# Expert tiles of 256 rows with streamed gate/up weights, and a reordered attention unit

**Profiler page.** One profiled execution on the slowest core, in us unless ns is written; L12 is line 12 of the kernel. 1 busy time (PEld: TensorE's weight loads), 2 busy tenths in 40 slices (PEclk: granted clock), 3 DMA queues, 4 the chain that ended last, 5 costly groups with the idle time before them and its releaser, 6 DMA issues.

```text
span 1929.1 us, 34416 instructions
## 1 busy us (share of the span) xinstructions
PE 1687.0 (87%) x10133; PEld 938.3 (49%) x10133; DVE 1462.9 (76%) x4709; ACT 1045.6 (54%) x2307; POOL 894.5 (46%) x886
## 2 busy tenths in 40 slices
PE   4434299999999989989999999999999998998797
PEld 3434156666675644444444444444444444443266
DVE  5655133333345699999999999999999998999766
ACT  1110033333333367767777777777777776776552
POOL 2766600000023056666666566566566566565300
PEclk9555599999999999999999999999999998999999
DMA  5766433333235235434434434434434434443389
GB/s 173 268 254 242 143 98 109 107 108 95 88 87 108 76 81 88 73 70 86 82 64 102 82 63 105 78 61 100 82 64 100 81 65 92 74 79 73 109 284 350
DMA packets 191740, 218.91 MB, mean 113 GB/s; under 512 B 60568, under 2 KB 154011, under 8 KB 189517
## 3 DMA queue, kind: packets, MB, share of 16 engines
q1 hardware_dynamic: 178892, 182.68, 40.2%
q0 software_dynamic: 12672, 34.10, 5.4%
HBM read 95.70 MB, written 76.69 MB: 89 GB/s over the span
## 4 chain that ended last, share of the span: by engine, by line
PE 61%; DVE 15%; DMA 5%; SPq 3%; issue 2%; ACT 2%; DVEq 0%
PE c_ps L1012 11%; PE c_ps L930 11%; PE c_ps L951 10%; PE c_ps L964 9%; PE c_ps L912 6%; DVE c_ps L1181 6%; PE c_ps L1030 6%; DVE c_ps L1151 4%; DMA at_qst<-c_mpart 3%; PE c_ps L1080 2%; SPq L762 2%; PE c_ps L920 2%; PE c_ps L1004 1%; PE c_ps L1022 1%; ACT at_prob L1293 1%
## 5 line engine op out<-in xcount | busy, mean ns | idle before, releaser
L1293 ACT ACTIVATE at_prob<-c_ps 128x512 f32<-128x512 f32 (+2 forms) x1248 | 655.2, 568 | 284.9 <-DVE c_ps L1181 255.3
L1181 DVE TENSOR_TENSOR c_ps<-c_ps,att_bias 128x240 f32<-128x240 f32 (+2 forms) x896 | 376.4, 439 | 43.9 <-PE c_ps L951 43.9
L1151 DVE CUSTOM_DVE_ANT_1 c_ps<-c_ps,att_biasT 128x512 f32<-128x512 f32 x600 | 404.0, 700 | 0.5 <-PE c_ps L930 0.5
L951 PE MATMUL c_ps<-at_qst,at_kst 99*128 99x512 bf16 (+3 forms) x1152 | 323.2, 335 | 48.0 <-DMA at_qst<-c_mpart 41.8
L964 PE MATMUL c_ps<-at_prob,c_vst 128*32 128x512 f32 (+3 forms) x3072 | 321.2, 497 | 4.8 <-ACT at_prob L1293 3.0
L930 PE MATMUL c_ps<-at_kst,at_qst 96*128 96x512 bf16 (+3 forms) x1152 | 308.2, 330 | 1.8 <-ACT c_rest L1276 0.8
L1012 PE MATMUL c_ps<-ffn_wgu,ffn_xT 128*128 x544 | 258.7, 598 | 3.2 <-ACT ffn_xT L1334 2.6
L1400 POOL TENSOR_TENSOR c_ra<-c_qkf,att_cos 128x512 f32<-128x512 f32 x64 | 81.5, 1274 | 377.3 <-ACT c_qkf L1267 377.1
L1207 DVE SCALAR_TENSOR_TENSOR ffn_th<-ffn_th,c_ps 128x256 f32<-128x256 f32 x136 | 57.3, 421 | 254.8 <-ACT ffn_th L1340 254.8
L1156 DVE TENSOR_REDUCE c_mp<-c_ps 128x1 f32<-128x512 f32 (+3 forms) x352 | 222.4, 632 | 0.0
L951 PEld LDWEIGHTS c_ps<-at_qst,at_kst 99*128 99x128 bf16 x1152 | 99.4, 98 | 240.7 <-ACT at_prob L1293 85.5
(11 more groups left out here) (146 smaller groups left out, 2444.6 us busy)
## 6 DMA issues: line engine op xcount, KB each, us to landing
at_qst<-c_part SPq DMA_DIRECT2D x144, 128.0 KB, 3.9
at_kst<-c_part SPq DMA_DIRECT2D x144, 128.0 KB, 4.9
ffn_x<-queue_x SPq DMA_DIRECT2D x136, 128.0 KB, 2.0
tiles_y<-ffn_y SPq DMA_DIRECT2D x136, 128.0 KB, 1.7
at_xb<-in_x SPq DMA_DIRECT2D x8, 1024.0 KB, 6.2
xT<-a_xT SPq DMA_DIRECT2D x8, 1024.0 KB, 11.9
att_xT<-xT SPq DMA_DIRECT2D x8, 1024.0 KB, 5.5
gate<-at_z SPq DMA_DIRECT2D x32, 256.0 KB
```

The lines of the kernel that those rows point to most:

```text
L951: ins = M.matmul(st_ps[:, at:at + e - c], kst[j][0:KROWS + MROWS, h, kt * P:(kt + 1) * P], qst[j][0:KROWS + MROWS, h, kt * P + c:kt * P + ...
L1151: ins = V.tensor_tensor_reduce(out=scores, in0=scores, in1=table, scale=1.0, scalar=LOWEST, op0=ALU.add, op1=ALU.max, accum_out=out[:, h, ...
L1181: V.tensor_tensor(near, near, bias[:, j * G + h:j * G + h + per, 0:w], ALU.add).then_inc(biased, 1)
L1293: nc.scalar.activation(prob[:, at:at + per, c:e], bank(u, "piece", q)[:, 0:per * (e - c)].rearrange("p (h k) -> p h k", h=per), ACT.Exp).t ...
```

**Old kernel.**

| what | value |
|---|---|
| time, median of 3 runs | 1932.14 us (1930.03 to 1934.01) |
| the profiled execution | 1930.91 us, of which the span is 1929.1 us |
| busy share of the span | TensorE 87%, VectorE 76%, ScalarE 54%, GpSimd 46% |
| routing stage, until the engines pass into the next stage | 0 to 223 us |
| expert stage, first transposes to last down matmul | 226 to 679 us |
| after it: attention, then the output stage | 679 to 1929 us |
| mean DMA throughput | 113 GB/s, 218.91 MB moved |

**Task.**

```python
xn = layernorm(x)                                # no scale or shift
q, k, v = heads_split(xn @ Wq), heads_split(xn @ Wk), heads_split(xn @ Wv)
q, k = rope(q), rope(k)
scores = einsum(q, k) / sqrt(16) + rel_emb[bucket(i - j)]     # 32 distance buckets
attn = softmax(where(causal, scores, -1e9))
s = (attn @ v) @ Wo
probs = softmax(xn @ router_weight.T)            # 8 experts
top_v, top_i = top_k(probs, 2); top_v /= top_v.sum(-1)
for e in range(8):
    gate, up = split(xn @ gate_up_proj[e].T)     # 256 + 256 columns
    acc += combine[e][:, None] * ((silu(gate) * up) @ down_proj[e].T)
out = x + s * silu(acc)
```

**Patch.** It does four things. Expert tiles have R = 256 rows instead of 128, and at most 71 of them run instead of 136. Their gate/up product comes out transposed (the weights are the stationary operand, the tokens the moving one), so the hidden rows need no transposes; the gate and up weights of a tile (512 KB) are loaded from DRAM for each tile into one of three buffers, where before all eight experts' weights were loaded once during routing. The first routing block of 1024 tokens becomes two of 512, and x is loaded ahead of the constants. The padding of the queues is written by SyncE with direct DMAs of 256 rows, while GpSimd only scatters. UNIT and MAXI have another order of the same steps.

```diff
+R = 2 * P
-NX = 2 * B * S // P + E
+NX = (2 * B * S + E * (R - 1)) // R
 # routing
+BLOCKS = [(0, 0, T // 2), (0, T // 2, T // 2)] + [(b, 0, T) for b in range(1, B)]
+            load(0)
             for dst, name in (constants):
                 sp.dma_start(dst[:], cst[name]).then_inc(cst_loaded, 16)
-            load(0, 0)
-            load(1, 1)
+            load(1)
...
-                sp.dma_start(ffn["wgu"][:, bass.ds(blk, 1)], cst["wgu"][:, bass.ds(blk, 1)]).then_inc(ffn["loaded"], 16)
...
+            sp.wait_ge(pad_ready, 1)
+            for e in range(E):
+                row = nc.sync.value_load(padi[0:1, e:e + 1], min_val=0, max_val=DUMMY - R)
+                sp.dma_start(xs[bass.ds(row, R), :].rearrange("(c p) d -> p c d", p=P),
+                             zero[:].unsqueeze(1).to_broadcast([P, R // P, D])).then_inc(pad_done, 16)
...
-            pool.wait_ge(pad_ready, 1)
-            for e in range(E):
-                nc.gpsimd.indirect_dma_start(
-                    xs[:, :], bass.IndirectOffsetOnAxis(ap=padi[:, e:e + 1], axis=0),
-                    zero[:], None, bounds_check=NROW - 1, oob_is_err=False).then_inc(pad_done, 16)
 # attention
-MAXI = [max_items()[n] for n in (0, 5, 4, 3, 2, 1, 15, 19, 7, ...)]
+MAXI = [max_items()[n] for n in (0, 29, 15, 20, 11, 1, 10, 7, 35, ...)]
-UNIT = ('mmmL s sm sm sB sm s sm s '
-        'sNmmt smm svm smt sm smmv spmm smx '
-        'sm sm sv smm smv sp sm smmxm '
-        'sm smv smvg sm smmxm sm svm sv '
-        'sm s s sv sTx s svv ')
+UNIT = ('mmmL sm s sm sBN sm s s sm '
+        'smm s smm s smvmmtmm sv smmm sxm '
+        'smv s s smmmv sm s s spm '
+        'smvtm smvm smp smmx smm smvm sgm sv '
+        'sxT s sv s sx s svv ')
 # experts, SyncE
-U = 4
+U = 3
-TAIL = 36
+TAIL = 18
+            def load_weights(t):
+                if t >= U:
+                    sp.wait_ge(fgu_psum, 2 * (t - U) + 2)
+                e = nc.sync.value_load(tab[0:1, 1, t:t + 1], min_val=0, max_val=E - 1)
+                sp.dma_start(wgu[:, t % U], cst["wgu"][:, bass.ds(e, 1)].rearrange("p o k n -> p (o k) n")
+                             ).then_inc(wgu_loaded[t % U], 16)
 # experts, TensorE: each tile is two halves f = 0, 1
-                    ins = M.matmul(gu_ps[:, j % 2, :], fxT[:, j % 2, k, :],
-                                   wgu[:, bass.ds(e, 1), k, :].rearrange("p o n -> p (o n)"),
-                                   start=(k == 0), stop=(k == KD - 1))
+                for c in range(2):
+                    for k in range(KD):
+                        at = c * F + f * P
+                        ins = M.matmul(gu_ps[:, f, c * R:(c + 1) * R], wgu[:, t % U, k, at:at + P],
+                                       fxT[:, t % 2, k, :], start=(k == 0), stop=(k == KD - 1))
-            def transpose_h(t, j): ...
+            def half(t, f):
+                if f == 0:
+                    if t == TB:
+                        pe.wait_ge(att["loaded"], 16 * (4 + 2 * H))
+                    if t < NX - 1:
+                        transpose_x(t + 1)
+                    now[0], now[1] = now[1], expert(t)
+                gate_up(t, f)
+                if t >= 1:
+                    down(t - 1, f, now[0])
 # experts, ScalarE
-            def copy_h(t, j): ...
```

More of the change, by code:

```diff
@@ L44 @@
 WB = P + DMAX - 1
-QCAP = B * S
-NX = 2 * B * S // P + E
+R = 2 * P
+QCAP = B * S + R
+NX = (2 * B * S + E * (R - 1)) // R
 DUMMY = E * QCAP
-NROW = DUMMY + E * P
+NROW = DUMMY + E * R
 QTERM = (0, 0, 0, 1, 1, 2)
@@ L156, in phase_a, with past_tiles @@
         CST = 16 * 7
[L158 to L166, removed]
+        BLOCKS = [(0, 0, T // 2), (0, T // 2, T // 2)] + [(b, 0, T) for b in range(1, B)]
+        NBLK = len(BLOCKS)
+        TILE0 = [sum(nt for _, _, nt in BLOCKS[:k]) for k in range(NBLK)]
+        def past_tiles(k):
+            return sum(nt for _, _, nt in BLOCKS[k % 2:k:2])
         block = ctx.enter_context(nc.Block())
@@ L171, in _, with load, store @@
         def _(sp):
-            for dst, name in ((wr, "wr"), (ident, "ident"), (lowerf, "lower"),
+            def load(k):
+                b, t0, nt = BLOCKS[k]
+                rows = slice(b * S + t0 * P, b * S + (t0 + nt) * P)
+                sp.dma_start(xb[:, k % 2, 0:nt], x[rows, :].rearrange("(t p) d -> p t d", p=P)
+                             ).then_inc(x_loaded[k % 2], 16)
+            def store(k):
+                b, t0, nt = BLOCKS[k]
+                j = k % 2
+                sp.wait_ge(xT_ready, (TILE0[k] + nt) // 2)
+                sp.dma_start(xT_dram[b, :, :, t0 * P:(t0 + nt) * P], xT[:, j, :, 0:nt * P]).then_inc(xT_stored[j], 16)
+                sp.wait_ge(slot_ready, k + 1)
+                sp.dma_start(slots_dram[b].rearrange("p (c t) -> p c t", c=2)[:, :, t0:t0 + nt],
+                             slot[:, j].rearrange("p (c t) -> p c t", c=2)[:, :, 0:nt]).then_inc(slot_stored[j], 16)
+                sp.dma_start(dl_dram[b, :, t0:t0 + nt], dl[:, j, 0:nt]).then_inc(slot_stored[j], 16)
+            load(0)
+            for dst, name in ((ident, "ident"), (wr, "wr"), (lowerf, "lower"),
                               (rev, "rev"), (eoff, "eoff"), (fone, "fone")):
@@ L207, in for_later @@
                              ).then_inc(f_stored, 16)
             sp.wait_ge(f_stored, 16)
[L210 to L216, removed]
-            for j in range(2):
[L218 to L222, removed]
+            for k in range(NBLK):
+                if k + 2 < NBLK:
+                    sp.wait_ge(xn_ready, TILE0[k + 1])
+                    load(k + 2)
+                store(k)
+                if k >= 1:
+                    for_later(k - 1)
@@ L228, in _ @@
             nc.gpsimd.memset(zero[:], 0.0).then_inc(zero_ready, 1)
-            nc.gpsimd.iota(pcol[:], [[0, 1]], channel_multiplier=1,
-                           allow_small_or_imprecise_dtypes=True).then_inc(iota_ready, 1)
             nc.gpsimd.iota(tnum[:], [[1, NX]], channel_multiplier=0,
                            allow_small_or_imprecise_dtypes=True).then_inc(iota_ready, 1)
-            def scatter(blk, j):
-                pool.wait_ge(xn_ready, blk * T + T)
-                pool.wait_ge(slot_ready, blk + 1)
+            for k, (_, _, nt) in enumerate(BLOCKS):
+                pool.wait_ge(xn_ready, TILE0[k] + nt)
+                pool.wait_ge(slot_ready, k + 1)
@@ L237, in scatter @@
                 pool.sem_inc(ppassed, 1)
                 for c in range(2):
-                    for t in range(T):
+                    for t in range(nt):
                         nc.gpsimd.indirect_dma_start(
[L241 to L246, removed]
@@ L254, in _, with root @@
             for j in range(2):
-                pool.wait_ge(scattered[j], 16 * NT)
-            pool.wait_ge(pad_done, 16 * E)
+                pool.wait_ge(scattered[j], 32 * sum(nt for _, _, nt in BLOCKS[j::2]))
         @block.scalar
         def _(act):
-            def root(blk):
-                act.wait_ge(var_ready, blk + 1)
-                nc.scalar.activation(sd[:], var[:], ACT.Sqrt).then_inc(sd_ready, 1)
+            def root(k):
+                act.wait_ge(var_ready, k + 1)
+                nt = BLOCKS[k][2]
+                nc.scalar.activation(sd[:, 0:nt], var[:, 0:nt], ACT.Sqrt).then_inc(sd_ready, 1)
@@ L264, in _ @@
             root(0)
[L266 to L272, removed]
+            for k, (_, _, nt) in enumerate(BLOCKS):
+                if k >= 2:
+                    act.wait_ge(xT_stored[k % 2], (k // 2) * 16)
+                for c in range(nt // 2):
+                    act.wait_ge(xnT_psum, TILE0[k] // 2 + c + 1)
+                    nc.scalar.copy(xT[:, k % 2, :, c * 256:(c + 1) * 256],
@@ L273, in block_ @@
                                    ps[:, c % 2, :].rearrange("p (k s) -> p k s", k=KD)
                                    ).then_inc(xT_ready, 1)
-                    if c == 2 and not last:
-                        root(blk + 1)
-            pairs(act, block_)
+                    if c == nt // 2 - 2 and k + 1 < NBLK:
+                        root(k + 1)
         @block.vector
@@ L301, in norms @@
[L301 to L305, removed]
+            def norms(k):
+                j, nt = k % 2, BLOCKS[k][2]
+                v.wait_ge(x_loaded[j], (k // 2) * 16 + 16)
+                for t in range(nt):
                     V.bn_stats(stats[:, t, :], xb[:, j, t, :]).then_inc(dve, 1)
                     n[0] += 1
-                v.wait_ge(dve, base[0] + n[0])
+                v.wait_ge(dve, n[0])
@@ new lines, in norms @@
+                V.tensor_scalar(var[:, 0:nt], mv[:, j, 0:nt, 1], EPS, None, ALU.add).then_inc(var_ready, 1)
+                v.wait_ge(var_ready, k + 1)
+                v.wait_ge(sd_ready, k + 1)
+                seq(V.reciprocal(r0[:], sd[:]) if nt == T else V.reciprocal(r0[:, 0:nt], sd[:, 0:nt]))
+                seq(V.tensor_tensor(r1[:, 0:nt], r0[:, 0:nt], r0[:, 0:nt], ALU.mult))
```

(231 more changed lines are left out.)

232 lines of the change are left out of this document (86 added, 146 removed).

**Forecast.** The prediction took routing as bound by GpSimd, the expert stage by TensorE, and attention by nearly full VectorE and TensorE. It summed 1932 - 18 - 13 - 2 - 2 = 1897 us, with 1873 to 1920 us in 8 of 10 cases.

**Outcome.** The kernel now needs 3.4% more time.

The changed kernel takes 1998.18 us (median of 4 runs, 1993.91 to 2007.15), against 1933.08 us before in the same comparison: the ratio is 1.0341, with a 95% interval of 1.0299 to 1.0382. It is 3.4% slower. The profiled execution after is the longest of its four, 2007.15 us, with a span of 2005.3 us; the medians lie 65.1 us apart.

What follows compares the result with a forecast made beforehand.

Steps and rivals of the forecast that it cites:

- Attention does the same work in another order: Attention: VectorE busy 194.47 and TensorE 189.48 of 200 us, so an order wins at most 5.5 of 200; taken as -2 us.
- The strongest way to the other side: Attention: both full engines wait 1.2 us more in each of 32 units, 38 us, ending at 1935 us; slower overall 0.10.
- Expert stage: Experts on TensorE: 71 tiles of 5.60 us, 398 us, against 136 of 3.02, 411 us: -13 us.
- bridged loads: Expert stage: larger tiles also bridge the initial loads, -2 us.
- Routing: Routing on GpSimd: eight padding calls leave the path, 10 us, and the first scatter counts 8 us sooner: -18 us.

**Why the prediction was wrong.**

The forecast was 1897 us, faster; measured were 1998 us, slower by 3.4%. The main cause is one step of the attention unit. A unit works through 39 pieces (blocks of scores), and the new order puts its second transpose step, which turns queries and keys for a later unit, behind piece 25 instead of behind piece 12. The twelve transfers that build the next stacks of keys and queries (128 KB each) can start only behind it; they are then issued in one run of 7.7 us, the last lands some 8 us later, and the next unit's first matmuls for the row maxima wait for it, 2.5 us in a unit. With that one step moved forward to behind piece 16, and all else of the change kept, the kernel took 1897.2 us, ratio 0.979 (0.975 to 0.984).

Point by point:

- *Attention does the same work in another order, and two nearly full engines leave an order little to win: -2 us.* This is the step that failed. It measured +92.4 us over 31 units, 3.0 us a unit. With the old order put back, all else kept, the kernel took 1906.8 us; the new order alone on the kernel before cost 92.8 us. The forecast bounded what an order can win by the idle time of the two full engines, and put no price on what it can lose. It looked only at the engines that compute, and not at the data that cross from one unit to the next through SyncE's queue. The trace before had the numbers: of the twelve stack transfers the first was issued 23.8 us and the last 10.8 us before the next unit wanted them, in a unit of 35.9 us, and the diff moved the step that releases them back by 13 of 39 pieces.
- *The strongest way to the other side: the new order leaves both full engines waiting 1.2 us more a unit, 38 us.* Right place, wrong size: 3.0 us a unit. Where the clock stayed up, a unit mostly took 38.1 to 39.2 us, against mostly 35.9 before and 36.3 with the transpose step moved forward; where it fell, 40.2 to 41.5. So some 2 us were the late stacks, and where the clock fell another 2 us came on top. The forecast had no term for the clock.
- *Expert stage, -13 us by tile time and -2 us by bridged loads.* This held: the stage became 17.0 us shorter, and a tile of 256 rows took 5.61 us, against 5.60 forecast. Eight weight loads for each half stayed hidden, and streaming 512 KB of weights a tile, which lifted the DMA rate from 100 to 198 GB/s between 250 and 550 us, made TensorE wait for nothing in that stretch.
- *Routing, -18 us, of which 10 by padding taken off GpSimd and 8 by an earlier first scatter.* This was off too, by 14 us: it measured -4.4 us. Both parts came as counted: the padding, 10 us, left GpSimd's path, and the first scatter started 8.0 us sooner. But the scatters then ran from 26.5 to 214.3 us instead of 34.6 to 208.2, 14 us longer, as GpSimd stood 4 to 9 us at five of the borders between blocks, where it had stood 1 to 2 us at each. VectorE's wait for the scatter of two blocks ago, 10.0 us at the longest, points to the unequal blocks, half ones first; no run undid this, so it is read from the trace only.

Without the attention term the forecast would have been 1899 us; the changed kernel with the transpose step early took 1897.2. That the two meet is partly chance: routing gave 14 us less than forecast, while the repaired kernel's median is about 10 us below that with the old order of attention put back (1906.8 us, from another comparison). How much of these 10 us is the order's own is open: the wait for the row maxima, 48 us before, is gone with it, but most units take 36.3 us against 35.9, and in the two traces the 31 units differ by only some 3 us.

**What to carry to other kernels.**

Before reordering a software pipeline, list every value that passes from one iteration to the next through a queue, and for each the time from its producer's step, over issue and landing, to its first consumer; a reorder that eats this slack costs every iteration, however full the engines look. Many small transfers issued by one queue should be fed in parts: here twelve in one run landed too late, while six early and six late did not, with the last producer at the same place in the order. And an order of steps is tuned as a whole: the new order of the row maxima alone, under the old order of all other steps, cost 36 us.

**What the runs showed of the hardware that was not expected.**

In the changed kernel TensorE stood 2.1 to 3.0 us once a unit, and its granted clock fell in most units, to 0.91 on the mean of 1000 to 1200 us; with the transpose step early, without that stand, it was 1.00. The kernel before stood too, for the row maxima, mostly 1.4 us a unit, and had 1.00 in that window:

```profile
1049.69 0.60 PE L951 MATMUL c_ps<-c_qst,c_kst 99*128 99x512 bf16 x2 [1.45 <-DMA c_qst<-c_mpart]
```

The length of the stand is not the whole of it: some units of the changed kernel with 2.1 to 2.7 us kept the clock, and with the new order of the row maxima alone, where the stand was mostly 1.5 us, the window had 0.96. No run changed the stand alone. In the changed kernel the eight back transposes behind the stand took 1.91 us in most units and 1.04 us in others, the two levels of 1.2 and 2.4 GHz; the kernel before had both, but 1.04 us in most:

```profile
1054.69 1.91 PE L931 MATMUL c_ps<-att_ident,at_oT 128*128 128x128 f32 x8
```

The same transposes where only the transpose step was moved forward:

```profile
1023.18 1.04 PE L931 MATMUL c_ps<-att_ident,at_oT 128*128 128x128 f32 x8
```

The transfers between places of the on-chip memory were slow beside others of this case. 128 KB of the stacks landed 3.9 to 5.0 us after issue (median by tile) before, where 128 KB of token rows from DRAM took 2.0 us. In the changed kernel, with twelve in a run, the stacks took 4.8 to 5.9 us, and the last of a run up to 8.3 us, where 512 KB of weights from DRAM took 3.8 us.
